# Cross attention of a four-layer network: the loop over pairs of batches written out

**Profile.** How to read it: one execution, slowest core, us unless ns; L and a number is a source line. 1 busy time by engine, 2 the same in 40 slices (tenths; PEclk the granted TensorE clock), 3 DMA queues, 4 the chain that set the end, 5 groups by cost and what they waited for, 6 DMA issues and landing times. The chain is left out here.

```text
span 2655.4 us, 66274 instructions
## 1 busy us (share of the span) xinstructions
PE 2407.2 (91%) x19853; PEld 1825.5 (69%) x19853; DVE 2092.4 (79%) x4399; ACT 1732.8 (65%) x4448; POOL 693.7 (26%) x895
## 2 busy tenths in 40 slices
PE   5975799999999946999999999698999999999798
PEld 3662477777777624777777777496777777776698
DVE  4457888888888678888888888578888888887766
ACT  2420377777777622777777777424777777777697
POOL 2000233333333101333333332254333333332000
PEclk9988899999999967999999999798999999999899
DMA  5620323332332201323323332103233233221100
GB/s 153 209 81 0 82 62 85 79 80 66 84 78 51 57 8 38 87 60 90 78 61 85 78 75 72 41 0 80 60 89 79 61 85 78 70 65 35 73 1 13
DMA packets 69774, 181.20 MB, mean 68 GB/s; under 512 B 14232, under 2 KB 41228, under 8 KB 69100
## 3 DMA queue, kind: packets, MB, share of 16 engines
q1 hardware_dynamic: 69584, 179.23, 27.4%
HBM read 71.34 MB, written 0.82 MB: 27 GB/s over the span
## 5 line engine op out<-in xcount | busy, mean ns | idle before, releaser
L941 DVE TENSOR_REDUCE attn_mx<-attn_pmax 100x1 f32<-100x484 f32 (+1 forms) x2304 | 1405.9, 653 | 279.1 <-PE attn_pmax L741 263.4
L1067 ACT ACTIVATE attn_pbuf<-attn_sc 128x400 f32<-128x400 f32 x2304 | 1060.7, 513 | 231.4 <-PE attn_sc L762 193.5
L741 PE MATMUL attn_pmax<-attn_T,attn_R 96*100 96x484 f32 (+1 forms) x2304 | 943.4, 412 | 3.0 <-ACT all_xnT L206 1.8
L762 PE MATMUL attn_sc<-attn_R,attn_T 100*128 100x400 f32 (+1 forms) x2304 | 822.8, 372 | 26.5 <-ACT attn_pbuf L1067 26.0
L762 PEld LDWEIGHTS attn_sc<-attn_R,attn_T 100*128 100x128 f32 (+1 forms) x2304 | 423.5, 185 | 123.2 <-ACT attn_pbuf L1067 60.1
L741 PEld LDWEIGHTS attn_pmax<-attn_T,attn_R 96*100 96x100 f32 x2304 | 387.5, 169 | 171.1 <-DVE attn_mx L941 94.3
L782 PE MATMUL attn_acc<-attn_pbuf,all_vaug 128*32 128x200 f32 x9312 | 482.7, 340 | 2.4 <-ACT attn_pbuf L1067 1.8
L782 PEld LDWEIGHTS attn_acc<-attn_pbuf,all_vaug 128*32 128x32 f32 x9312 | 263.8, 110 | 173.4 <-issue 97.1
L1143 POOL TENSOR_TENSOR attn_clo<-all_cT,attn_chi 128x362 fp32r<-128x362 f32 (+1 forms) x174 | 167.7, 964 | 345.2 <-ACT attn_chi L1029 344.9
L1129 POOL TENSOR_TENSOR attn_hl<-attn_qb,attn_hl 32x100 fp32r<-32x100 f32 x192 | 75.5, 393 | 642.6 <-ACT attn_hl L1050 642.4
L1137 POOL TENSOR_TENSOR attn_R<-attn_ms,all_mask 4x400 fp32r<-4x400 f32 x192 | 163.9, 854 | 278.6 <-ACT attn_ms L1056 273.5
(11 more groups left out here) (337 smaller groups left out, 3053.0 us busy)
## 6 DMA issues: line engine op xcount, KB each, us to landing
attn_T<-attn_khi SPq DMA_DIRECT2D x384, 180.5 KB, 3.8
all_cT<-in_ctxT SPq DMA_DIRECT2D x64, 722.0 KB, 4.2
attn_T<-attn_klo SPq DMA_DIRECT2D x192, 180.5 KB, 3.9
bidaf_cN<-in_ctx SPq DMA_DIRECT2D x16, 704.0 KB
ffn_w<-in_L_fc1T SPq DMA_DIRECT2D x1, 2048.0 KB, 8.2
ffn_w<-in_L_fc2T SPq DMA_DIRECT2D x1, 2048.0 KB, 13.1
ffn_bias<-in_L_bias SPq DMA_DIRECT2D x1, 1024.0 KB
all_X<-in_x SPq DMA_DIRECT2D x1, 800.0 KB
```

Of the source, the lines that this page charges most:

```text
L741: nc.tensor.matmul(pmax[0:S, k % MR, 0:MC[c]], R[0:KROWS, g, h, :], T[0:KROWS, par, g, at:at + MC[c]], start=True, stop=True).then_inc(max ...
L762: nc.tensor.matmul(sc[0:n, t % SR, 0:GQ], T[0:SROWS, par, g, t * P:t * P + n], R[0:SROWS, g, :, :].rearrange("p h s -> p (h s)"), start=Tr ...
L941: dve.tensor_reduce(mx[:, sp, h, c:c + 1], pmax[0:S, k % MR, 0:MC[c]], AX.X, ALU.max)\
L1067: act.activation(pbuf[:, place(g, t // 2), t % 2, :], sc[:, t % SR, 0:GQ], ACT.Exp)\
```

**Starting point.**

- time, median of 3 runs: 2659.12 us (2657.26 to 2660.23)
- the profiled execution's own time: 2657.33 us
- its span: 2655.4 us
- instructions in it: 66274
- TensorE products busy: 2407.2 us (91%)
- VectorE busy: 2092.4 us (79%)
- ScalarE busy: 1732.8 us (65%)
- GpSimd busy: 693.7 us (26%)
- mean granted TensorE clock: 0.947
- instruction fetches, two queues: 190 packets, 1.98 MB
- loop passes of layer 1: about 77.6 us each, from 311 us on

**Task.**

```python
def _L1_xattn_ref(query, key, value, Wq, bq, Wk, bk, Wv, bv, Wo, bo):
    ...
    q = (query @ Wq.T + bq).reshape(N, Lq, HEADS, HEAD_DIM)
    k = (key @ Wk.T + bk).reshape(N, Lk, HEADS, HEAD_DIM)
    v = (value @ Wv.T + bv).reshape(N, Lk, HEADS, HEAD_DIM)
    scale = 1.0 / jnp.sqrt(jnp.float32(E))
    energy = jnp.einsum('nqhd,nkhd->nhqk', q, k) * scale
    score = jax.nn.softmax(energy, axis=-1)
    out = jnp.einsum('nhqk,nkhd->nqhd', score, v).reshape(N, Lq, E)
    return out @ Wo.T + bo
```

**Patch.** The loop over pairs of batches is a loop of the program's writer now and not of the engine: all eight pairs are written out, with constants as batch numbers and wait values, on TensorE, VectorE, ScalarE, GpSimd and SyncE, in each of the three layers. The alignment of TensorE's loop goes with it. What the steps compute, and their order, stay.

```diff
         def fori_steps(eng, body):
 
-            if eng is nc.tensor:
-                eng.addr_align(256, max_nops=16)
-
             def two_batches(it):
                 for par in range(2):
                     for g in range(NG):
                         body(par, g, 2 * NG * it + NG * par + g, 2 * it + par)
 
-            with eng.Fori(0, B // 2 - 1) as it:
+            for it in range(B // 2):
                 two_batches(it)
-            two_batches(B // 2 - 1)
...
             stack(0, 0, first=True)
-            with sp.Fori(0, B // 2 - 1) as it:
+            for it in range(B // 2 - 1):
                 for par in range(2):
                     b = 2 * it + par
                     sp.wait_ge(v_psum, VU * (b + 1))
```

**Outcome.** New time over old: 0.9843, so faster.

| | before | after |
|---|---|---|
| time, median of 5 runs | 2657.26 us (2656.02 to 2660.23) | 2617.34 us (2615.19 to 2617.46) |
| span of the profiled execution | 2655.4 us | 2614.1 us |
| instructions in it | 66274 | 57565 |
| TensorE products busy | 2407.2 us (91%) | 2394.8 us (92%) |
| mean granted TensorE clock | 0.947 | 0.950 |

The kernel became faster: ratio 0.9843, 95% interval 0.9826 to 0.9860, that is 39.9 us by the medians and 41.3 us by the two spans.

A forecast was written before the change was run, and what follows sets the result against it. TensorE was taken to set the pace in the attention of layers 1 to 3. Jumps removed, 25.5 to about 28 us, plus at most half of 3 to 8 us of clock, gave 2629 us, range 2619 to 2639 us.

The forecast's parts named there:

- the passes can only get shorter where TensorE stands still: Attention of layers 1 to 3: TensorE sets the pace; inside the loops it stands still only at the jump back, 1.37 us.
- The first term: Attention loops, layers 1 to 3: removing 6 jumps back a layer ends TensorE's waits, 25.5 us or about 28 us.
- The second term: TensorE's granted clock after a jump: if the standstill lowers it, up to another 3 to 8 us return; half taken at most.
- register arithmetic and the DMA issues give nothing: Attention loops: both stand off TensorE's path, so removing or changing them gains nothing.
- straight code brings no wait for instructions: Written-out passes: several thousand more instructions a layer fetched once; the straight last pass shows no wait for that.
- the loss near 2713 us: Written-out passes: an engine runs dry 48 times for 1.7 us, 82 us lost against 28 won; chance of slower 0.07.

**Why the gain was larger than forecast.**

The forecast was 2629 us with 2619 to 2639 us as its range; measured were 2617.34 us, ratio 0.9843 (0.9826 to 0.9860).

The main cause of the gain is that ScalarE no longer jumps back. In the loop its next instruction came 2.4 us after each jump, behind a fetch of code; TensorE, at most three score banks ahead, stood still for 1.6 us of that. With ScalarE's passes alone written out the kernel took 2621.79 us beside 2660.31 us, ratio 0.9851, the full gain; with all engines but ScalarE written out it took 2656.01 us, ratio 0.9984. Of the 41 us that the three layers' attention became shorter, the standstills themselves were 29 us and the spells of half clock behind 7 of them 11 us.

- That the passes can only get shorter where TensorE stands still, and that it does so only at the jump back, behind ScalarE: right for the standstills, some 29 of the 41.0 us. The passes went from 77.57 to 75.95 us, and TensorE is busy throughout. The other 11 us lay in stretches where TensorE was busy, at half clock.
- The first term, 18 jumps, 8.5 us a layer or, by starts of products, about 28 us in all: right in mechanism and size, 29.2 us (18 times 1.62 us). The lower figure, from the noted idle time of 1.37 us a jump (25.5 us), was too low because a product's end in the trace is modelled; the steps between starts, 1.74 less 0.2 us, gave the better one.
- The second term failed, and it put the time outside the range: that the standstill brings down the clock was stated with an "if", "up to another 3 to 8 us", of which half at most was taken. It was 11.2 us. That is the step that failed: the term had the right mechanism and was sized too small, and even its upper end, 8 us, was below what came. The trace of the kernel before holds 7 spells of 3.4 us at half clock behind the 18 jumps, each costing 1.6 us; I had looked at one pair of passes (79.0 us at a mean clock of 0.98 beside 77.4 us at 1.00), not counted the spells over the three layers, and then halved the term for doubt. Taken whole, 28 + 11 us, the forecast would have been 2618 to 2620 us. Of the 11.7 us between forecast and result some 9 us are this term, 1.9 us the start from a median of 2659.12 us where five runs gave 2657.26 us, and 1 us the first term. That standstills bring such spells without any jump was shown by holding ScalarE up with useless copies in the kernel after: 9 spells at 2.0 us of standstill, none at 1.6 us, each in one profiled execution.
- That register arithmetic and the DMA issues give nothing: right for TensorE, VectorE, GpSimd and SyncE, ratio 0.9984 (0.9971 to 0.9998) with these four written out and passes as long as before. For ScalarE it is open. Its register arithmetic stands off TensorE's path, but it makes up most of the difference between the 405 instructions of its loop's pass and the 268 of a written-out one, and VectorE's loop of 270 jumped at next to no cost. Whether a loop of ScalarE without it would have cost nothing was not measured.
- That straight code brings no wait for instructions: right. Fetches rose from 190 to 265 packets (1.98 to 3.42 MB) and no engine is seen waiting for one; the loss near 2713 us did not come. ScalarE's own code caused more fetches in the loop than written out: with ScalarE alone written out there were 14 fetches on the queue that it shares in six passes of layer 1, and 29 before.
- Not said in the forecast: why ScalarE and not TensorE. TensorE's jump, with 1,615 instructions a pass, cost 0.04 to 0.08 us and no fetch; ScalarE's, with 405, 2.4 us and a fetch at each of the 18. With ScalarE written out and VectorE's loop lengthened from 270 to 463 instructions by waits that were already met, VectorE issued nothing until 2.75 to 3.10 us after its jump, in place of 0.27 to 0.35 us. The Trainium skill, "Runtime: NRT & Kernel Launch", section "Instruction fetch mechanics", gives TensorE four times the room for instructions of the other engines (2048 against 512). The trace agrees as far as TensorE goes, with its 1,615 instructions. ScalarE's 405 are fewer than 512 too and yet were fetched anew at every jump, so for the other engines the measurement decides.

**What to carry to other kernels.**

Look at each engine's first instruction behind its jump back. An idle time put down to issue, on one engine, can be a fetch of code: look for a packet of the instruction queues inside it. Here writing out that engine's loop alone was enough (ratio 0.9851 beside 0.9843 for all engines, with 51 packets of code for TensorE in place of 152). A standstill of TensorE cost its own length and, from 1.7 us on in these runs, a spell of half clock in some of its cases; count those spells in the whole trace before sizing the gain, and do not guess a term that can be counted. Measure a standstill between starts of products, not by their modelled ends.

**What the runs showed of the hardware.**

- A jump back cost next to nothing or 2.4 to 3.1 us. On VectorE it went with the length of the loop's code: 0.3 us with 270 instructions a pass and 2.75 to 3.10 us with 463. ScalarE took 2.4 us with 405, and up to 0.2 us in loops of 7 to 34; TensorE under 0.1 us with 1,615. Where between the short and the long loops the step lies on each engine wasn't measured, nor how far TensorE's room goes.
- Standstills of TensorE of 1.58 us at full load brought no spell of half clock in 18 cases, those of 1.71 to 2.02 us 23 in 54, those of 2.43 us 8 in 18; behind VectorE's lengthened loop standstills of 2.03 to 2.42 us brought 9 in 18. Each spell lasted 3.4 us (three of the 40 lasted 6.8 us) and those of 3.4 us cost about 1.6 us.
- Written-out code of five engines, 265 packets (3.42 MB) in the whole kernel, was fetched beside a mean of 70 GB/s of data with no visible wait.
